# Expert layers of a two-layer network: weights loaded two groups ahead instead of one, the first two from ScalarE's queue

**Profiler page.** One profiled execution on the slowest core, in us unless ns is written; L12 is line 12 of the kernel. 1 busy time (PEld: TensorE's weight loads), 2 busy tenths in 40 slices (PEclk: granted clock), 3 DMA queues, 4 the chain that ended last, 5 costly groups with the idle time before them and its releaser, 6 DMA issues. The chain is left out here.

```text
span 8735.5 us, 363007 instructions
## 1 busy us (share of the span) xinstructions
PE 6911.3 (79%) x139406; PEld 5085.5 (58%) x139406; DVE 6222.5 (71%) x21391; ACT 4953.5 (57%) x15639; POOL 2851.8 (33%) x2702
## 2 busy tenths in 40 slices
PE   6888888888888886634399999999999999996634
PEld 5667666677677674313266666666666666663313
DVE  8788888888888887862366666666666666667852
ACT  3444444444444445620287878788787878886620
POOL 0000000000000002321266666666666666664321
PEclk9999999999999996555699999999999999996555
DMA  3333333333333333333011111111111111112332
GB/s 80 91 90 90 94 89 93 89 93 90 93 88 94 87 96 84 91 90 103 19 31 31 31 31 31 27 29 31 31 31 31 30 27 30 31 31 65 92 91 96
DMA packets 1061892, 562.27 MB, mean 64 GB/s; under 512 B 454208, under 2 KB 1007236, under 8 KB 1060160
## 3 DMA queue, kind: packets, MB, share of 16 engines
q1 hardware_dynamic: 1056064, 534.48, 23.6%
q0 software_dynamic: 4096, 4.17, 0.2%
HBM read 374.78 MB, written 162.59 MB: 62 GB/s over the span
## 5 line engine op out<-in xcount | busy, mean ns | idle before, releaser
L1370 POOL TENSOR_TENSOR c_prob<-c_prob,c_inv 128x784 f32<-128x784 f32 x1030 | 1539.4, 1495 | 1381.8 <-DVE c_inv L1483 1381.8
L1567 ACT ACTIVATE c_prob<-c_score,c_low 128x196 f32<-128x196 f32 x4124 | 1828.6, 454 | 2.2 <-DVE c_low L1429 2.2
L440 ACT ACTIVATE c_V<-c_v_ps 128x512 f32<-128x512 f32 x1224 | 734.5, 600 | 1562.1 <-PE c_v_ps L528 1560.7
L528 PE MATMUL c_v_ps<-c_wv,c_xT 128*32 128x128 f32 x39168 | 1435.5, 284 | 154.2 <-issue 153.3
L528 PEld LDWEIGHTS c_v_ps<-c_wv,c_xT 128*32 128x32 f32 x39168 | 1170.3, 114 | 408.7 <-issue 281.1
L225 DVE TENSOR_TENSOR c_band<-c_A,c_mask 128x2016 f32<-128x2016 f32 x612 | 1365.2, 2249 | 2.3 <-DMA c_A<-att_hbm 2.0
L1617 PE MATMUL c_probT_ps<-c_ident,c_prob 128*112 128x128 f32 (+1 forms) x8224 | 1147.1, 284 | 0.0
L1617 PEld LDWEIGHTS c_probT_ps<-c_ident,c_prob 128*112 128x112 f32 (+1 forms) x8224 | 874.6, 129 | 245.5 <-issue 198.8
L1555 ACT ACTIVATE c_probT<-c_probT_ps 112x512 f32<-112x512 f32 x1028 | 615.3, 599 | 706.2 <-PE c_probT_ps L1617 706.0
L1483 DVE RECIPROCAL c_inv<-c_total 128x4 f32<-128x4 f32 x1030 | 179.7, 175 | 1147.3 <-ACT c_prob L1567 593.6
L1429 DVE CUSTOM_DVE_ANT_0 c_score<-c_score_ps,c_bias_in 128x196 f32<-128x196 f32 x3072 | 906.4, 350 | 0.8
(11 more groups left out here) (200 smaller groups left out, 11565.2 us busy)
## 6 DMA issues: line engine op xcount, KB each, us to landing
att_hbm<-c_att SPq DMA_DIRECT2D x136, 648.0 KB
c_A<-att_hbm SPq DMA_DIRECT2D x1088, 72.0 KB, 2.3
f_w<-L_w SPq DMA_DIRECT2D x32, 2048.0 KB
c_xin<-xp SPq DMA_DIRECT2D x69, 512.0 KB, 6.0
c_xres<-xp SPq DMA_DIRECT2D x68, 512.0 KB
x<-c_xout SPq DMA_DIRECT2D x68, 512.0 KB
f_xg<-x SPq DMA_DIRECT2D x68, 512.0 KB, 4.2
f_xg<-out SPq DMA_DIRECT2D x68, 512.0 KB, 4.1
```

What stands on the lines that cost most here:

```text
L440: act.activation(dst.rearrange("p j c -> p (j c)"), v_ps[f % 2][:], ACT.Copy).then_inc(v_kept, 1)
L528: last = pe.matmul(v_ps[f % 2][32 * p:32 * p + 32, C * t:C * t + C], xT[slot - 2][di][:, 4 * j + dj:4 * j + dj + 4, :].rearrange("c w r -> ...
L1370: pool.tensor_tensor(prob[m % 4][:], prob[m % 4][:], bcast(inv[m % 4][:], 2, NKEY), ALU.mult).then_inc(prob_ready, 1)
L1567: last = act.activation(prob[m % 4][:, p, :], score[m % 2][:, p, :], ACT.Exp, bias=low[m % 4][:, p:p + 1], scale=-1.0, accum_out=total[m % ...
```

**Starting point.**

| what | value |
|---|---|
| time, median of 3 (lowest to highest) | 8691.21 us (8684.43 to 8705.65) |
| the profiled execution, its own time | 8738.99 us |
| its span | 8735.5 us |
| TensorE, VectorE, ScalarE, GpSimd busy | 79%, 71%, 57%, 33% |
| hardware DMA queue | 534.48 MB, 23.6% of 16 engines' span |

**Computes.**

```python
B, S, D, E, H, O, K = (4, 16384, 128, 64, 512, 128, 8)   # B and S from the input, x is (4, 128*128, 128)
logits = jnp.einsum('bsd,ed->bse', x, gate_w) + gate_b
probs = jax.nn.softmax(logits, axis=1)
vals, idx = jax.lax.top_k(probs.transpose(0, 2, 1), K)
...
pooled = jnp.einsum('bked,bke->bed', gathered, topv)
h = jnp.concatenate([pooled.transpose(1, 0, 2), ones], axis=-1)
h = jax.nn.gelu(jnp.einsum('ebd,edh->ebh', h, weight1), approximate=False)
h = jnp.concatenate([h, ones], axis=-1)
out = jnp.einsum('ebh,eho->ebo', h, weight2)
...
outputs = outputs.at[jnp.arange(Bn)[:, None], flat_idx].add(weighted)

# the network
x = x + _L0_conv_ref(_ln_c(x), ...)
t = t + _L0_ffn_ref(_ln_t(t), ...)
x = x + _L1_conv_ref(_ln_c(x), ...)
t = t + _L1_ffn_ref(_ln_t(t), ...)
```

**Modification.** The rings of w1, w2 and bias get a length of their own, WRING, which is 2 as before. The loads of groups 0 and 1 move to ScalarE's queue, at the start of the layer ahead of the gate loop. SyncE issues the loads of group g (2 to 7) when group g-2 is finished, where it waited for group g-1.

```diff
+WRING = 2
...
+        def load_weights(engine, g):
+
+            w = g % WRING
+            engine.dma_start(w1_sb[w][:], w1_g[g:g + 1, 0:C, :, :].rearrange("g d e h -> d (g e) h")).then_inc(w_loaded[w], 16)
+            engine.dma_start(w2_sb[w][:].rearrange("h e k o -> h e (k o)"),
+                             w2_g[g:g + 1, :, 0:HID, :].rearrange("g e (h k) o -> h (g e) (k o)", k=HC)).then_inc(w_loaded[w], 16)
+            for j in range(4):
+                engine.dma_start(bias1[w][32 * j:32 * j + B], w1_g[g:g + 1, C, j::4, :].to_broadcast((B, 2, HID))
+                                 ).then_inc(w_loaded[w], 16)
...
-            for it in range(E // EG // 2):
-                for u in range(2):
-                    g = it * 2 + u
-                    sp.wait_ge(pre_ready, g * 2)
-                    sp.wait_ge(out_summed, g * 2)
...
+            for g in range(WRING, E // EG):
+                sp.wait_ge(pre_ready, (g - WRING + 1) * 2)
+                sp.wait_ge(out_summed, (g - WRING + 1) * 2)
+                load_weights(sp, g)
...
         def _(act):
             act.wait_ge(weights_in, 64)
             act.wait_ge(consts_d, 1)
+            for g in range(WRING):
+                load_weights(act, g)
             with act.Fori(0, NSLOT // 2, 1) as it:
...
-                    pe.wait_ge(w_loaded[u], (it + 1) * 96)
+                    pe.wait_ge(w_loaded[g % WRING], (g // WRING + 1) * 96)
```

More of the change, by code:

```diff
@@ L672, in ffn_phase @@
         pooledT = sb("pooledT", [128, E, 32])
-        w1_sb = [sb(f"w1_{i}", [128, EG, HID]) for i in range(2)]
-        w2_sb = [sb(f"w2_{i}", [128, EG, HC, C]) for i in range(2)]
-        bias1 = [sb(f"bias1_{i}", [128, 2, HID]) for i in range(2)]
+        w1_sb = [sb(f"w1_{i}", [128, EG, HID]) for i in range(WRING)]
+        w2_sb = [sb(f"w2_{i}", [128, EG, HC, C]) for i in range(WRING)]
+        bias1 = [sb(f"bias1_{i}", [128, 2, HID]) for i in range(WRING)]
         bias2 = sb("bias2", [E, C])
@@ L730, in ffn_phase @@
         turned_kept = sem("turned_kept")
-        w_loaded = sems("w_loaded", 2)
+        w_loaded = sems("w_loaded", WRING)
         hid_summed = sem("hid_summed")
@@ L964, in _ @@
                         dve.wait_ge(hid_ready, g * 2)
-                        dve.tensor_tensor(pre[i], hid_ps[i][:], bias1[u][:, i, :], ALU.add).then_inc(pre_ready, 1)
+                        dve.tensor_tensor(pre[i], hid_ps[i][:], bias1[g % WRING][:, i, :], ALU.add).then_inc(pre_ready, 1)
                     for i in range(2):
@@ L1080, in _ @@
                                              pooledT[:, g * EG + 4 * i + j, :],
-                                             w1_sb[u][:, 4 * i + j, :], start=True, stop=True, tile_position=(0, 32 * j),
+                                             w1_sb[g % WRING][:, 4 * i + j, :], start=True, stop=True, tile_position=(0, 32 * j),
                                              skip_group_check=True)
@@ L1095, in _ @@
                                 last = pe.matmul(out_ps[i][32 * j:32 * j + 32, 0:C], hidT[i][:, k, 32 * j:32 * j + 32],
-                                                 w2_sb[u][:, 4 * i + j, k, :], start=(k == 0), stop=(k == HC - 1),
+                                                 w2_sb[g % WRING][:, 4 * i + j, k, :], start=(k == 0), stop=(k == HC - 1),
                                                  tile_position=(0, 32 * j), skip_group_check=True)
```

**Effect.** The kernel now needs 1.5% less time.

| kernel | median of the timed runs (four each) | ratio to the kernel before, 95% interval |
|---|---|---|
| before | 8690.72 us (8684.43 to 8705.65) | 1 |
| changed | 8564.89 us (8551.64 to 8568.78) | 0.9851 (0.9836 to 0.9867) |

The change makes the kernel 125.8 us faster, 62.9 us for each of the two layers.

The account below looks back on a forecast made before the run. It took the expert stage to be bound by weight loads and work that never overlap; 66 to 78 us saved less 12 at the gate, about 60 a layer, 120 for both, gave 8570 us, within 8540 to 8610.

Parts of the forecast that it names:

- seven waits of 15.3 us: Expert stage before the change: TensorE waits for the next group's weights seven times, 106.9 us of the stage's 174.7.
- eight groups of work of 8.5 us: Expert stage before the change: the time outside the waits, 67.8 us for eight groups, 8.5 each.
- 12.8 us for a group's 4.26 MB back to back: Expert stage's weight loads: estimated pace per group, from a fixed 2.5 us and 3.0 us per MB.
- The wait for load 2: Changed expert stage: load 2 is issued at 8.5 us of the stage and lands at 23.8.
- 96.3 us, or 108.8: Changed expert stage: when the last group's work ends, 96.3 us at the estimated pace, 108.8 at 15.3 us a load.
- the range of 66 to 78: Expert stage: the saving forecast for a layer, 66 to 78 us, all on the path.
- 12 us a layer, 5 to 25: Gate: cost of ScalarE's issuing and of 8.5 MB flowing beside the row loads, 12 us a layer, 5 to 25 possible.
- ScalarE's own time: Ahead of ScalarE's first gate slot: 5.0 us to issue a group's loads, so 10 us for groups 0 and 1.
- a row load to be needed every 5.6 us: Gate: row loads are needed every 5.6 us and take 4.1, beside weights flowing for 26 to 31 us.
- 60 us a layer: Whole layer: net saving after the gate's cost, about 60 us, 120 for both layers, 1.4%.
- The strongest way to be slower: Gate: ScalarE held by a full queue, row loads behind the weights, ending near 8720 us; chance of slower 0.03.
- the 87: Gate, in the slower case: 87 us lost at each gate against 72 saved.

**Why the prediction was right.**

**What happened.** The kernel got 125.8 us faster (8690.7 to 8564.9 us, ratio 0.9851, 0.9836 to 0.9867) because a group's weights are now moved while another group is worked on. In the kernel before, the request for group g waited for group g-1 although the buffer had been free since group g-2, so no load ran ahead of the work at all, and transfer and work took turns: over one load of 15.3 us the DMA engines were busy for a share of 0.80 and TensorE did nothing, over the 7.9 us of work behind it the share was 0.01. In the changed kernel the share is 0.94 from load 2's issue to the start of the last group (78.2 us), and the expert stage of a layer went from 174.7 to 94.2 us. With the earlier request alone, and all loads left behind the gate, the kernel took 8519.6 us (ratio 0.9820). With the first two loads moved ahead of the gate loop and the later ones still asked for one by one it took 8685.4 us (0.9990, 0.9978 to 1.0003), which is no gain clear of the spread. So the earlier request is the main cause.

**The chain that bounds the stage.** The prediction read seven waits of 15.3 us out of a stage of 174.7, and eight groups of work of 8.5 us. This held. After the change 32.6 us of waits are left in a stage of 94.2, so the work takes 61.6 us, 7.7 a group. The work too got shorter, by 6.2 us, which the prediction did not foresee. It did not need it: with transfers setting the pace, shorter work only lengthens the waits, except in the last group, which took 8.1 us for 8.5. Nor can it be put down to the many waits that went: with the first two loads ahead of the gate and six of the seven waits at full length the work took 61.4 us. Part of it is group 1, which follows group 0 without a wait: its w1 matmuls take 1.90 us where those behind a wait (3.0 to 10.2 us) take 3.3 to 3.6.

**The pace of the transfers.** The prediction took 12.8 us for a group's 4.26 MB back to back, worked out from two lengths of transfer. From group 2 to group 7 (8387.48 to 8449.80 us) the changed kernel started a group every 12.5 us. The wait for load 2 was right too, with group 2 starting 23.8 us into the stage as forecast. The stage was forecast at 96.3 us, or 108.8 if each load still took 15.3 us, and measured at 94.2: 1.7 us less from the pace and 0.4 from the last group. Its saving of 80.5 us lies just above the range of 66 to 78, by these two differences. That bytes set the pace was shown by leaving w2 out of six groups: the stage fell to 68.6 us with every instruction of the engines in place. At a share of 0.94 a longer lead would bring little more. The Trainium skill, page "DMA: Bandwidth & Descriptors", section "Specifications", puts the limit of HBM for one core at about 358 GB/s. The 328 GB/s over the stage's loads lie below it, but over 10 us of them (8387 to 8397 us) the trace shows 374 GB/s, so the measurement decides and the page's figure is not a ceiling here.

**The cost at the gate.** The prediction counted 12 us a layer, 5 to 25, for ScalarE's issuing and for weights flowing beside the row loads; measured were 16.2 (the row loads issued over 377.3 us instead of 361.1). Both mechanisms were right, and the size was a quarter too small. ScalarE's own time was taken as 10 us for two groups and measured at 22.6: the first group took 5.7 us to issue, the second 16.8, while the first was still moving. Not all of that reached the gate. In the timeline of the changed kernel the first two slots' rows land late by 10.7 us together, and the other 5.5 us come by way of ScalarE, which freed a row buffer late. With only one group ahead of the gate the gate took 369.9 us: VectorE's wait for the first rows grew from 5.7 to 14.5 us, which is the whole 8.8 us, while ScalarE was free in time. This is two queues sharing the DMA engines, at a busy share of 0.96. The prediction also took a row load to be needed every 5.6 us; VectorE's slots are 5.7 us apart, which changes nothing. The Trainium skill, page "DMA: Bandwidth & Descriptors", section "Queues, rings and completion order", states that each engine takes turns between the queues that have work for it; the first row load agrees with that, since it landed after 13.4 us with 4.26 MB of weights issued ahead of the gate and after 12.7 us with 8.5 MB, so it didn't wait for all of them.

**The sum.** 60 us a layer were forecast, 72 saved and 12 lost; 80.5 - 16.2 = 64.3 were found in the trace and 62.9 timed. So the saving was 8.5 us larger than the middle of the forecast and the cost 4.2 larger, and that 8570 us came within 5 us of the measured 8564.9 is in part luck, since the two errors cancel by half. The strongest way to be slower was a gate that loses 87 us because ScalarE is held until most of the weights have moved and the row loads stand behind them. The prediction gives no working for the 87, and no run shows such a loss. ScalarE was indeed held, for 22.6 us instead of 10, but the row loads did not stand behind all the weights, and the loss stopped at 16.2 us.

**What to carry to other kernels.**

With two buffers, ask for the next load when the buffer itself is free and not when the step before is done; look in the windows view for DMA share and TensorE busy time taking turns (0.80 and idle, 0.01 and busy), since such a pair can run side by side. Here a pair of 15.3 and about 8 us became a round of 12.5 us. Take the two halves of such a change apart: here the earlier request alone was worth 85 us a layer, and putting the first two loads ahead of the gate as well took 21 of them back, 16.5 of these at the gate. Behind the gate there were 120 us in which 8.5 MB moved unseen, while ahead of it the same bytes shared the DMA engines with loads that the gate waits for, and their issue held ScalarE. The forecast of a ring needs two numbers, the bytes at full rate and the round of one buffer (load plus work, divided by the number of buffers), and the larger one is the pace, as far as two kernels can show it. With full weights the estimates are 12.8 us for the bytes and (15.3 + 7.9) / 2 = 11.6 for the round, and 12.5 was measured. With half the bytes they are 2.16 MB at 3.0 us, 6.5 us, and (9.9 + 7.5) / 2 = 8.7, and 8.8 was measured.

**What the runs showed of the hardware.**

Two queues didn't share the DMA engines evenly. Beside the weights, the first 0.52 MB of rows took 12.7 us, 41 GB/s, and the first two row loads together, 1.05 MB, about 21 us, 50 GB/s, while the engines moved about 300 GB/s in all (304 over the first 33 us of the gate). The rows are pieces of 512 bytes and the weights pieces of 2 KB; whether that is the reason was not tried.

An issue from an engine's queue isn't a fixed price. The same w2 transfer was issued by ScalarE in 0.60 us with nothing ahead of it and in 6.67 us behind another group, and four small bias copies in 4.67 and 9.68 us. ScalarE, which has work to do, stood still for all of it. On SyncE's queue, which does nothing else, w2 of group 3 was issued in 4.93 us in the changed kernel (not shown), and SyncE had nothing else to issue meanwhile.

TensorE's granted clock changed from group to group. The windows view of the changed kernel gives the w1 matmuls of group 0, those of group 1, which start without a wait, and those of group 2 behind a wait of 10.2 us:

```profile
8363.70:8367.30 3.60, 3.59 (x17) 0.62 (x17) 0.69 (x1) 1.89 (x2) 0.00 (x0) 0.50 0.00 0
8371.20:8373.20 2.00, 1.97 (x28) 0.47 (x16) 0.98 (x2) 0.09 (x1) 0.00 (x0) 1.00 0.09 24
8387.50:8391.10 3.60, 3.60 (x17) 0.63 (x17) 0.69 (x1) 0.63 (x1) 0.00 (x0) 0.50 1.05 386
```

The granted clock was 0.50 (1.2 GHz), 1.00 (2.4 GHz) and 0.50. Over the stage it was 0.62 before and 0.75 after. That is not a second gain to be added: the work fell from 67.8 to 61.6 us, but it fell to 61.4 as well in the kernel that kept six of the seven waits at full length (granted clock 0.66), and the transfers set the pace of the changed stage. In the kernel before, a group's 64 w2 matmuls took 1.95 us in five groups and about 3.4 in the other three (not shown), though every group but the first stood behind a wait of 15 us; what decides between them, no run shows.
